# Second attention of a two-layer block: half-batch logits, normalising on ScalarE, and another order of four TensorE steps

### What does this kernel compute?

```
h = layernorm(x) * (1 + ca) + sa
q, k, v = split(h @ qkv_w.T + qkv_b)
for o in OFFSETS:            # 0..32, 48, 64, 96, 128, 192
    lg[o] = (q . shift(k, o)) / sqrt(8) * (1 + q . scale_embed[o]) + pos_bias[o]
p = softmax(lg over offsets)      # positions before the start are masked
out = sum_o p[o] * shift(v, o) * if_gain
gate = sigmoid(h @ gate_w.T + gate_b)
x = x + ga * ((out * gate) @ out_w.T + out_b)
```

### What was edited?

VectorE's `add_bias`, `maxima` and `shift` (now `lower`) each become two instructions, one per block of 128 rows, and run as bias 0, bias 1, maxima 0, subtraction 0, maxima 1, subtraction 1. ScalarE's exponentials follow in two steps, and `near_logits` becomes two steps with `residual` between them. VectorE takes the statistics and the output gate ahead of the bias addition. Normalising moves to ScalarE as `rstd * x + shift`, and GpSimd makes `shift = -mean * rstd` in two more operations. TensorE runs `outputs` ahead of `gate`, `scores` ahead of `project_out` and `head_sums` ahead of `turn_back`, and a matmul of 8 columns, whose result nobody reads, follows the waits ahead of the scores. A memset of one column precedes the statistics. ScalarE takes the exponentials ahead of `projected`, and the second half of the gate (`gate_factors`) behind it.

The diff, cut to its core:

```diff
@@ attention1: GpSimd
             def rstd_of(b):
                 pool.wait_ge(stats_done, b.x + 1)
+                hold(pool, y_done, 1, b, 0)
                 nc.gpsimd.tensor_tensor(rstd[:], mv[:, :, 1], s["eps"][:, 0:TB], ALU.add).then_inc(rstd_done, 1)
-                pool.wait_ge(rstd_done, b.x * 2 + 1)
+                pool.wait_ge(rstd_done, b.x * 4 + 1)
                 nc.gpsimd.tensor_tensor(rstd[:], rstd[:], s["pm5"][:, 0:TB], ALU.pow).then_inc(rstd_done, 1)
+                pool.wait_ge(rstd_done, b.x * 4 + 2)
+                nc.gpsimd.tensor_tensor(shift[:], mv[:, :, 0], rstd[:], ALU.mult).then_inc(rstd_done, 1)
+                pool.wait_ge(rstd_done, b.x * 4 + 3)
+                nc.gpsimd.tensor_tensor(shift[:], none[:], shift[:], ALU.subtract).then_inc(rstd_done, 1)
@@ ScalarE
+            def normalise(b):
+                act.wait_ge(rstd_done, b.x * 4 + 4)
+                for k in range(TB):
+                    at = bass.ds(b.x * TB + k, 1)
+                    a = nc.scalar.activation(y[:, k, :], x[:, at, :].rearrange("p a d -> p (a d)"), ACT.Identity,
+                                             bias=shift[:, k:k + 1], scale=rstd[:, k:k + 1])
+                a.then_inc(y_done, 1)
...
-            def exps(b):
-                act.wait_ge(shifted, b.x + 1)
...
+            def exps(k):
+                def step(b):
+                    act.wait_ge(shifted, b.x * 2 + k + 1)
+                    nc.scalar.activation(ex[:, k], lg[:, k, :, 0:WIN], ACT.Exp)
+                    nc.scalar.activation(exf[:, b.k % 2, k], lg[:, k, :, WIN:], ACT.Exp).then_inc(exp_done, 1)
+                return step
...
-            run(act, [("T", take_p(0)), ("T", take_p(1)), ("A", modulate), ("T", take_p(2)), ("T", take_p(3)),
-                      ("A", queries_keys), ("A", factors), ("T", gate), ("D", projected), ("X", exps),
-                      ("X", values)])
+            run(act, [("T", take_p(0)), ("A", modulate), ("T", take_p(1)), ("T", take_p(2)), ("T", take_p(3)),
+                      ("A", queries_keys), ("A", factors), ("T", gate), ("X", exps(0)), ("X", exps(1)), ("D", projected),
+                      ("L", normalise), ("T", gate_factors), ("X", values)])
@@ TensorE, in score_waits
                 else:
                     pe.wait_ge(p_read, b.x * 4 - 4)
+                nc.tensor.matmul(ps[:, 0, 0:8], ident[:], ident[:, 0:8], start=True, stop=True)
...
-                     ("A", factors), ("T", gate), ("T", outputs), ("S", score_waits), ("D", project_out), ("S", scores),
-                     ("D", turn_back), ("S", head_sums), ("X", windows), ("T", gather)])
+                     ("A", factors), ("T", outputs), ("T", gate), ("S", score_waits), ("S", scores), ("D", project_out),
+                     ("S", head_sums), ("D", turn_back), ("X", windows), ("T", gather)])
@@ VectorE
             def statistics(b):
+                hold(v, stats_done, 1, b, 0)
+                nc.vector.memset(pause[:], 0.0)
...
-            def normalise(b):
-                v.wait_ge(rstd_done, b.x * 2 + 2)
...
+            def near_logits(k):
+                def step(b):
+                    v.wait_ge(s_full, b.x + 1)
+                    v.wait_ge(g_in, b.x * 16 + 16)
+                    hold(v, exp_done, 2, b, k - 1)
...
+            def add_bias(k):
+                def step(b):
+                    if b.k == 0:
+                        v.wait_ge(cleared, 4)
+                    v.wait_ge(s_read, b.x * 2 + k + 1)
+                    v.wait_ge(far_done, b.x + 1)
+                    nc.vector.tensor_tensor(lg[:, k].rearrange("p h n -> p (h n)"), lg[:, k].rearrange("p h n -> p (h n)"),
+                                            bias[:, k].rearrange("p h n -> p (h n)"), ALU.add).then_inc(ranged, 1)
+                return step
+
+            def maxima(k):
+                def step(b):
+                    v.wait_ge(ranged, b.x * 4 + 2 + k)
+                    nc.vector.tensor_reduce(mx[:, k], lg[:, k], AX_X, ALU.max).then_inc(ranged, 1)
+                return step
+
+            def lower(k):
+                def step(b):
+                    v.wait_ge(ranged, b.x * 4 + 3 + k)
+                    nc.vector.tensor_tensor(lg[:, k], lg[:, k],
+                                            mx[:, k].unsqueeze(2).to_broadcast([P, H, WIN + FAR_N]), ALU.subtract
+                                            ).then_inc(shifted, 1)
+                return step
...
-            run(v, [("X", add_bias), ("D", gated), ("L", statistics), ("X", maxima), ("L", moments), ("X", shift),
-                    ("L", normalise), ("T", divide), ("T", weighted), ("D", residual), ("S", near_logits),
-                    ("S", far_logits)])
+            run(v, [("L", statistics), ("D", gated), ("X", add_bias(0)), ("X", add_bias(1)), ("X", maxima(0)), ("X", lower(0)),
+                    ("X", maxima(1)), ("X", lower(1)), ("L", moments), ("T", divide), ("T", weighted), ("S", near_logits(0)),
+                    ("D", residual), ("S", near_logits(1)), ("S", far_logits)])
```

More of the change, by code:

```diff
@@ L1616, in attention1 @@
         gd = s["a1_gd"]
+        shift, pause = sb("shift", [P, TB]), sb("pause", [P, 1])
+        none = sb("none", [P, TB])
         setup, cleared = sem("setup"), sem("cleared")
@@ L1678, in _ @@
             nc.gpsimd.memset(hT[:, :, 0:PAD], 0.0)
+            nc.gpsimd.memset(none[:], 0.0)
             nc.gpsimd.memset(one[:], 1.0).then_inc(setup, 1)
@@ L1974, in moments @@
                 n.then_inc(stats_done, 1)
[L1976 to L1989 removed]
+            def near_logits(k):
[3 more added lines that the diff above has]
+                    hold(v, exp_done, 2, b, k - 1)
+                    nc.vector.tensor_tensor(
                         lg[:, k, :, 0:WIN].rearrange("p (r j) n -> p r j n", j=HG),
                         ps[:, 0:HJ, k * L:(k + 1) * L].rearrange("p r (j n) -> p r j n", n=WIN),
[L1992 to L1993 removed]
+                        gw[:, b.k % 2, k].rearrange("p (n r j) -> p r j n", r=HJ, j=HG), ALU.mult).then_inc(s_read, 1)
+                return step
             def far_logits(b):
@@ L1998, in far_logits @@
                 v.wait_ge(g_done, b.x + 1)
+                hold(v, exp_done, 2, b, 0)
                 at = TB * H * (HD + 1)
```

48 lines of the change are left out of this document (9 added, 39 removed).

### What does the profiler show before the change?

One profiled execution on the slowest core, in us unless ns is written; L12 is line 12 of the kernel. 1 busy time (PEld: TensorE's weight loads), 2 busy tenths in 40 slices (PEclk: granted clock), 3 DMA queues, 4 the chain that ended last, 5 costly groups with the idle time before them and its releaser, 6 DMA issues. The chain is left out here.

```text
span 1249.3 us, 24378 instructions
## 1 busy us (share of the span) xinstructions
PE 1007.7 (81%) x9153; PEld 595.4 (48%) x9153; DVE 815.4 (65%) x1845; ACT 551.8 (44%) x1023; POOL 574.7 (46%) x652
## 2 busy tenths in 40 slices
PE   3767789999999999999999994888898999544320
PEld 2333444444444444444444433777777778443220
DVE  4455567776877777676456642889799889457022
ACT  1124445555455554555554432565665664210210
POOL 4535546557646575444544444532232320026346
PEclk9998789999999999999999995699999998755675
DMA  4785554446353543523512212423223321131332
GB/s 127 189 174 103 116 115 113 103 112 150 70 133 100 123 127 80 127 69 80 187 45 102 75 62 70 156 86 105 72 86 104 86 76 49 32 107 40 97 95 77
DMA packets 90052, 125.52 MB, mean 100 GB/s; under 512 B 10634, under 2 KB 58688, under 8 KB 86224
## 3 DMA queue, kind: packets, MB, share of 16 engines
q1 hardware_dynamic: 69072, 86.50, 27.7%
q10 hardware_dynamic: 18816, 34.09, 9.1%
q0 software_dynamic: 2048, 3.37, 0.9%
HBM read 92.10 MB, written 32.25 MB: 100 GB/s over the span
## 5 line engine op out<-in xcount | busy, mean ns | idle before, releaser
L542 POOL TENSOR_TENSOR a_gw<-a_half,a_wb 128x512 f32<-128x512 f32 x128 | 163.0, 1273 | 244.0 <-ACT a_half L629 207.9
L1002 DVE TENSOR_REDUCE a_nmax<-ps 128x2 f32<-128x512 f32 (+1 forms) x192 | 131.0, 686 | 66.0 <-PE ps L724 65.9
L584 ACT ACTIVATE a_pr<-ps 128x512 f32<-128x512 f32 x192 | 114.4, 598 | 125.5 <-PE ps L713 123.1
L848 PE MATMUL ps<-a_e_hT,e_wg 128*128 128x512 f32 x272 | 146.0, 618 | 0.7 <-ACT a_th L631 0.7
L1149 DVE SCALAR_TENSOR_TENSOR a_up<-a_th,ps 128x512 f32<-128x512 f32 x136 | 92.9, 683 | 80.9 <-PE ps L861 78.7
L870 PE MATMUL ps<-a_hm,e_wd 128*128 128x512 f32 x272 | 143.5, 609 | 0.6 <-DVE a_hm L1161 0.6
L861 PE MATMUL ps<-a_e_hT,e_wu 128*128 128x512 f32 x272 | 143.9, 611 | 0.0
L629 ACT ACTIVATE a_half<-ps 128x512 f32<-128x512 f32 x136 | 81.0, 596 | 104.9 <-PE ps L848 104.9
L1161 DVE TENSOR_TENSOR a_hm<-a_up,a_gw 128x512 f32<-128x512 f32 x128 | 112.0, 875 | 1.9 <-POOL a_gw L542 0.6
L1709 POOL TENSOR_TENSOR a_prod<-a_q,a_kp 128x768 f32<-128x768 f32 (+1 forms) x32 | 53.5, 1694 | 111.1 <-PE ps L1917 107.6
L680 PE MATMUL ps<-a_mask,identb 128*128 128x256 bf16 (+1 forms) x192 | 64.6, 337 | 28.1 <-DVE a_nmax L1002 10.2
(11 more groups left out here) (266 smaller groups left out, 2056.0 us busy)
## 6 DMA issues: line engine op xcount, KB each, us to landing
a_wb<-e_wT_d ACTq DMA_DIRECT2D x128, 256.0 KB, 3.2
a_gw<-a_gd_d SPq DMA_DIRECT2D x16, 1024.0 KB, 4.8
a_qs<-a_terms_d SPq DMA_DIRECT2D x32, 384.0 KB, 5.5
a_ks<-a_terms_d SPq DMA_DIRECT2D x32, 384.0 KB, 6.6
a_gd_d<-a_gc SPq DMA_DIRECT2D x64, 132.0 KB, 2.5
a_terms_d<-a_parts SPq DMA_DIRECT2D x32, 192.0 KB, 2.2
a_terms_d<-a_parts SPq DMA_DIRECT2D x32, 128.0 KB, 2.6
a_terms_d<-a_parts SPq DMA_DIRECT2D x32, 64.0 KB, 2.5
```

What stands on the lines that cost most here:

```text
L542: nc.gpsimd.tensor_tensor(gw[:, par], half[:, par], wb[:, (u - 1) % RING], ALU.mult).then_inc(weighted, 1)
L584: nc.scalar.activation(dst, src, ACT.Exp).then_inc(exp_done, 1)
L848: nc.tensor.matmul(ps[:, G_BANK, :], wg[:, u, :], e_hT[:, c.k % 2, :], start=True, stop=True).then_inc(gates_full, 1)
L1002: nc.vector.tensor_reduce(dst, src, AX_X, ALU.max, negate=True).then_inc(m_read, 1)
```

### How long did it take before?

| | |
|---|---|
| median of three runs | 1253.83 us (1249.5 to 1261.64) |
| the profiled execution | 1251.07 us, its span 1249.3 us |
| second attention in the span | about 749.5 to 1085 us |
| busy in the whole span: TensorE, VectorE | 1007.7 us (81%), 815.4 us (65%) |
| busy in the whole span: ScalarE, GpSimd | 551.8 us (44%), 574.7 us (46%) |
| granted TensorE clock over the span | 0.902 of full speed |

### What did the forecast say?

Bound: VectorE's chain with TensorE's and GpSimd's waits. 16.66 + 0.1 + 0.3 = 17.06 us a stage saves 1.63, twelve times 19.6; less 4.2 for the ends, 15.4, so the median 1253.83 becomes 1238, range 1227 to 1252.

### Faster or slower?

New time over old: 0.9929, so faster.

The changed kernel took 1246.82 us (median of 20 runs, 1240.30 to 1258.63) against 1254.78 for the kernel before (20 runs, 1249.24 to 1261.64): a ratio of 0.9929, with an interval of 0.9907 to 0.9952, so 6 to 12 us faster. That is under 1%, inside the forecast range of 1227 to 1252, and half of the saving that was forecast (15.4).

A forecast was written before the change was run, and what follows sets the result against it.

The forecast's parts named there:

- The bound: Second attention, 18.69 us a stage: VectorE's chain with the waits that TensorE and GpSimd put into it.
- VectorE's bare stage: VectorE's steps in one stage after the change, without locks, stalls or low clock: 16.66 us, between 16.12 and 17.2.
- GpSimd's locks: GpSimd's small rstd products meeting VectorE's divide: 0 to 0.7 us a stage, taken as 0.1.
- The logit steps: VectorE's bias addition, maxima and subtraction, split into six instructions: 7.73 us, ending at 8.12 after the output gate.
- GpSimd: Its two products end ahead of the bias addition (2.42, not 3.01); four rstd operations beside divide take about 1.6 us.
- ScalarE at nothing: Normalising and two more exponentials on ScalarE: 13.1 us busy, under VectorE's 16.66, so costed at nothing.
- TensorE and the ring: From output gate through division, residual and TensorE's gather to the next gate: 16.24 us, 0.42 under VectorE's 16.66.
- The low clock and the stalls: TensorE, per stage: 0.2 us for gathers at low clock, 0.1 for issue stalls; 0.3 in all (0 to 1.0).
- The ends: Start and end of the second attention get longer: 1.5, 1.6 and 1.9 less 0.8, together 4.2 us.
- (b): Rival: TensorE's own work becomes the bound, 17.6 us a stage; 1245 us; chance 0.25 shared with another rival.
- (c): Rival: low clock from head sums to gather in most stages because TensorE stops twice there; slower, 1268 us; chance 0.1.
- (a): Rival: VectorE's bare sum of 16.66 a stage, no locks, stalls or low clock showing; 1234 us; chance 0.2.

The follow-up runs named there:

- heavy_before: Kernel before, with the dummy matmul of 8 columns and four more 128x128 products on TensorE in every batch: 1270.17 us (1.0095).
- light_after: Changed kernel with head sums for only the first 128 tokens of each batch, so less work on TensorE: 1240.37 us (0.9852).
- whole: Changed kernel with the halves undone: bias, maxima, subtraction and exponentials take a whole batch again: 1246.10 us (0.9861).
- norm_dve: Changed kernel with VectorE normalising again instead of ScalarE, and without GpSimd's two added operations: 1267.44 us (1.0097).
- heavy_after: Changed kernel with four more 128x128 products on TensorE in every batch, behind the dummy of 8 columns: 1253.26 us (0.9978).
- the pairs: Kernel before against changed kernel, both run again unchanged, then both without the first layer's attention and experts: 12.3 and 13.1 us apart.
- again_after: The changed kernel run and traced a second time, unchanged: 1244.63 us (0.9910).
- final: Changed kernel with whole batches, VectorE normalising the first three, unread TensorE products filling stops at both ends, late steps moved: 1244.73 us (0.9897).

### Why was the prediction right, and where it was not?

**The bound.** VectorE's chain with TensorE's and GpSimd's waits in it: right. Undisturbed stages are 17.66 before, where the ring sets them (heavy_before), and 16.22 after, where VectorE alone does (light_after): a gain of 1.44.

**VectorE's bare stage**, 16.66 (16.12 to 17.2, though its upper terms add up to 17.08): measured 16.22, and 0.1 for GpSimd's locks measured nothing. The logit steps came out right: 7.67 from the bias (842.63) to the moments (850.30), for 7.73 forecast; of that the halving itself is 0.24 (whole), for 0.54 forecast. The rest is shorter in two places: the near and far logits with the residual between them take 4.28 (853.63 to 857.91), where I had summed 3.63, 0.33 and 0.56, because the statistics now follow the far logits 0.29 after their start where the bias addition followed 0.56 after; and division and weighing take 3.05 (850.58 to 853.63) for 3.17.

**GpSimd**: right in the steady stages, where the bias halves take some 2.5 together, never 3.0, and rstd's first operation takes 0.20 where it took 2.32. In the start-up two pairs of halves took 4.67 and 4.69, beside products on GpSimd of 4.10 and 4.12, where the bias additions before took 3.66 and 2.46: some 3 us of VectorE more, which the forecast of the start has no term for. How much of it the start shows was not measured.

```profile
793.65 4.67 DVE L2027 TENSOR_TENSOR a_lg<-a_lg,a_bias 128x1104 f32<-128x1104 f32 x2
```

**ScalarE at nothing**: right in the steady stages. y is ready at 853.87 (853.00 and 0.87), well ahead of the next stage, in which TensorE transposes it, and norm_dve shows that the move is the part without which the rest loses.

**TensorE and the ring**: 16.24, 0.42 under VectorE; measured by heavy_after, 0.7 under it, and 15.50 of work without a wait. Right in kind.

**The low clock and the stalls, 0.3 a stage: the step that failed.** I took 0.2 for low-clock gathers and 0.1 for stalls that "mostly vanish" in the wait for the division, 0.6. That wait is not there: 0.4 us in all twelve stages. The stages above 16.22 make it 0.62 a stage in the first trace (16.84) and 1.41 in the second (17.63); the kernel before has 1.03 above its 17.66. Of the 0.62, four stages with stops at issue (16.96, 17.02, 17.04 and 18.38) make 0.38 and the two with the clock down 0.23: the clock was sized right in that trace, the stalls were not. In other words, I booked 0.7 of the old kernel's 1.03 as saved, and the new kernel has its own disturbances, as large on the mean of the two traces. They don't vanish, because VectorE no longer stands anywhere else: what TensorE loses beyond 0.7 in a stage is a wait for the gather, 5.5 and 12.2 us in all. With the bare stage 0.44 shorter than forecast the mean came out near the forecast's 17.06 all the same, at 16.84 and 17.63: two errors against each other, which is luck.

**The ends, 4.2**: 1.1 to 2.7 more at the start (1.5 forecast) and 3.6 to 4.0 at the end (2.7), 5 to 6 in all. What is missing at the end stands beside the two new stops, 2.07 and 3.35, and the low clock behind them; how it divides between these is not shown.

**The sum.** 12 x (18.73 - 17.24) = 17.9 by the means of the two pairs of traces, less 5.7, is 12.2: the pairs' 12.3 and 13.1. By twenty runs it is 8.0. The profiled execution of the changed kernel is the fastest of its twenty (1240.30), 6.5 under their median; if that, too, lies in the twelve stages, their usual excess over 16.22 is nearer to 1.2 than to 0.6. No trace of a median execution was taken to show it.

**The rivals.** (b) gave 1245, nearly the time measured, but not by its mechanism: TensorE is not the bound of an undisturbed stage. It is in the disturbed ones, and the sign that I gave for (b), over 0.5 a stage at the gate, stands at 0.46 and 1.0. (c), the low clock from head sums to gather, is in a few stages of the changed kernel, and the clock fell in eight of twelve of norm_dve. (a) is what an undisturbed stage is, and no trace has only such stages. The Trainium skill, "TensorE: Matmul & The Clock Gate", section "HAM oscillation", warns of waits that drop the clock; norm_dve and the start (0.62 with its stops, 0.94 filled) agree, though a share of the falls, below, came without such a wait.

### What carries over to other kernels?

Split a stage's time into its undisturbed length and what comes on top, from the list of its stages, before crediting a change with removing either: here the first fell by 1.44 and the second stayed. A stop of one engine costs what it exceeds that engine's room in the stage, so work out that room (16.22 - 15.50 here) before booking stops as hidden. A wait that one engine has for another is slack only if its end doesn't depend, round a ring, on the waiting engine's own work; adding a little work there tells. A part that takes little time by itself can keep another engine from stopping: norm_dve lost 1.35 in an undisturbed stage, and its mean stage of 19.35 stands 1.78 above that, for 0.62 and 1.41 in the changed kernel.

### What did the runs show of the hardware that was not expected?

The granted clock also falls without a stop that the trace shows. In the two traces of the changed kernel it fell eight times in 24 stages, seven of them for under 4 us; only one fall followed a stop of over 1 us within the 6 us ahead. Eight microseconds of again_after, columns as in the windows above: TensorE was busy nearly throughout, and then had 0.61 and 0.54.

```profile
1005.00:1007.00 2.00, 1.80 (x52) 0.91 (x35) 1.90 (x11) 2.00 (x5) 1.25 (x4) 1.00 0.70 167
1007.00:1009.00 2.00, 2.00 (x20) 2.00 (x20) 1.97 (x4) 1.59 (x4) 0.08 (x1) 1.00 0.37 95
1009.00:1011.00 2.00, 2.00 (x36) 1.83 (x35) 2.00 (x3) 0.00 (x0) 1.69 (x1) 0.61 0.66 182
1011.00:1013.00 2.00, 2.00 (x15) 1.88 (x12) 1.71 (x4) 1.26 (x2) 1.38 (x2) 0.54 0.83 342
```

The three longest falls in norm_dve, whole and final, of 10 to 14 us, began within 2 us of the end of stops of 1.5 to 2.3.

TensorE's stops at "issue", in which it waits for no semaphore that the profile shows, are 0.2 to 2.2 us long and once 4.5 (light_after). The DMA view names a queue "instruction"; in the twelve stages of the first trace it moved 32 blocks of some 16 KB, and one of them landed 1.37 us before the stop of 1.46 ended (the stretch of 2 us around it has the one block):

```profile
q8 instruction: 32, 0.52, 1.0%
...
866.40 0.26 PE L1889 MATMUL ps<-a_vb,a_pT 128*32 128x18 f32 x8 [1.46 <-issue]
...
q8 instruction: 1, 0.02, 3.0%
```

In twelve traces of the whole program TensorE stood so for over 0.25 us 105 times in the twelve stages, and 104 of these stops ended 1.1 to 1.8 us after such a block had landed (the 4.5 one 2.2 after), where some 13% of all moments lie so. So these stops go with the loading of instructions. That the loading causes them is not shown, since no run changed it, and most blocks, 24 of 32 in the first trace, came without a stop; the view doesn't tell for which engine a block is.
